# The seam between attention and the first factored feed-forward pass: input sums one group a step, chunk 0's weight sums one step later, last inputs through the input ring, one copy moved up

**Profiler page.** The page is one execution under the profiler, slowest core; times in us unless marked ns, Lnnn a source line. Parts: engine busy times, 40 slices in busy tenths (PEclk is TensorE's granted clock), DMA queues, the critical chain, the costliest instruction groups (busy, mean ns, idle before and its releaser), DMA issues.

```text
span 2552.6 us, 41729 instructions; the slowest of 8 cores (2536.2 to 2552.6 us)
## 1 busy us (share of the span) xinstructions
PE 2477.4 (97%) x12748; PEld 1159.1 (45%) x12748; DVE 1527.1 (60%) x3471; ACT 916.6 (36%) x1295; POOL 1111.3 (44%) x777
## 2 busy tenths in 40 slices
PE   7999999989999989999999999999999999999997
PEld 4444445443444434444444444444444444444443
DVE  4344444557776765676667665775677667574443
ACT  3443243323322443244234332552245325423410
POOL 0012112153436774577558621220577557653432
PEclk9999999999999999999999999999999999999999
DMA  9567668327979896888768666875467346544521
GB/s 192 114 151 146 127 107 155 102 71 198 245 222 190 204 240 155 216 213 226 162 220 239 215 177 212 202 173 178 167 192 229 141 172 201 168 175 136 168 85 72
DMA packets 150841, 444.05 MB, mean 174 GB/s; under 512 B 14592, under 2 KB 20736, under 8 KB 150624
## 3 DMA queue, kind: packets, MB, share of 16 engines
q1 hardware_dynamic: 120528, 386.85, 47.5%
q0 software_dynamic: 30096, 54.53, 17.4%
HBM read 397.03 MB, written 134.48 MB: 208 GB/s over the span
## 4 chain that ended last, share of the span: by engine, by line
PE 82%; DMA 6%; DVE 5%; issue 3%; POOL 2%; ACT 1%; DVEq 0%; SPq 0%; POOLq 0%; ACTq 0%
PE PS L544 30%; PE PS L651 24%; PE PS L579 6%; PE PS L465 5%; PE PS L420 4%; PE PS L408 4%; PE PS L441 4%; DMA A<-s_gu 3%; DMA s_gu<-A 2%; PE PS L398 1%; PE PS L499 1%; DVE NY L876 1%; DMA A<-wvt 1%; PE PS L707 1%; DVE BNS L845 1%
## 5 line engine op out<-in xcount | busy, mean ns | idle before, releaser
L544 PE MATMUL PS<-A 128*128 128x512 bf16 x4704 | 1031.8, 381 | 25.4 <-DMA A<-s_gu 14.4
L544 PEld LDWEIGHTS PS<-A 128*128 128x128 bf16 x4704 | 458.2, 98 | 596.4 <-issue 57.8
L651 PE MATMUL PS<-A 128*128 128x512 bf16 x3072 | 670.2, 379 | 0.0
L651 PEld LDWEIGHTS PS<-A 128*128 128x128 bf16 x3072 | 299.3, 98 | 355.8 <-issue 0.4
L1583 POOL TENSOR_TENSOR A<-A 128x512 bf16<-128x512 f32 x168 | 213.6, 1271 | 361.6 <-DVE A L1059 361.6
L1645 POOL TENSOR_TENSOR A<-A 128x1024 f32<-128x1024 f32 x63 | 148.5, 2357 | 441.6 <-DVE A L1140 321.7
L1266 ACT ACTIVATE A<-PS 128x512 bf16<-128x512 f32 (+5 forms) x246 | 174.2, 726 | 269.1 <-PE PS L408 107.3
L1568 POOL TENSOR_TENSOR A<-A 128x1024 f32<-128x1024 f32 x32 | 75.4, 2355 | 414.1 <-ACT A L1322 414.1
L1003 DVE SCALAR_TENSOR_TENSOR A<-PS,A 128x512 f32<-128x512 f32 x168 | 115.9, 690 | 186.9 <-PE PS L544 140.3
L1587 POOL TENSOR_TENSOR A<-A 128x512 bf16<-128x512 f32 x168 | 216.2, 1287 | 0.0
L1358 ACT ACTIVATE A<-PS 128x512 f32<-128x512 f32 x168 | 100.3, 597 | 292.7 <-PE PS L544 228.7
(11 more groups left out here) (135 smaller groups left out, 2661.6 us busy)
## 6 DMA issues: line engine op xcount, KB each, us to landing
A<-s_gu SPq DMA_DIRECT2D x144, 640.0 KB, 5.9
A<-s_gu SPq DMA_DIRECT2D x240, 256.0 KB, 5.5
A<-x_in SPq DMA_DIRECT2D x64, 512.0 KB, 11.7
A<-xa SPq DMA_DIRECT2D x64, 512.0 KB, 8.2
A<-xc SPq DMA_DIRECT2D x64, 512.0 KB, 5.8
s_gu<-A SPq DMA_DIRECT2D x48, 640.0 KB, 7.3
s_gu<-gu POOLq DMA_DIRECT2D x48, 512.0 KB, 12.2
xa<-A SPq DMA_DIRECT2D x32, 512.0 KB, 4.8
```

The lines of the kernel that those rows point to most:

```text
L544: ins = pe.matmul(b, A[:, w + cc * 128:w + (cc + 1) * 128], A[:, x + cc * 512:x + (cc + 1) * 512], start=(fresh and cc == 0), stop=(cc == ...
L651: ins = pe.matmul(b, A[:, H0 + hc * 1024 + t * 128: H0 + hc * 1024 + (t + 1) * 128], A[:, WD0 + hc * 1024 + dh * 512: WD0 + hc * 1024 + (d ...
```

**Starting point.**

| what | us |
|---|---|
| median of 3 runs | 2547.88 (2543.52 to 2548.55) |
| the profiled execution's own time | 2554.19 |
| its span, first to last instruction, slowest core (3) | 2552.6 |
| the other cores' spans | 2536.2 to 2550.6 |
| TensorE busy in the span | 2477.4 (97%) |
| VectorE, GpSimd, ScalarE busy | 1527.1, 1111.3, 916.6 |

**Reference program.**

```python
q, k, v = LN(x) @ Wq.T, LN(x) @ Wk.T, LN(x) @ Wv.T        # 1024 wide
out = softmax(causal(q k^T / 32)) @ v
x = x + LN(out)
gate, up = LN(x) @ wg.T, LN(x) @ wu.T                      # 3072 wide, weights int * 1/127
x = x + LN((silu(gate) * up) @ wd.T)
```

**Patch.** It touches six places, all at the seam:

1. Units 36 to 39 are loaded into the ring `XI`, like 32 to 35. Their loads are issued two by two in SyncE's steps 26 and 27 (before: four in step 25), after the ring's buffers are free.
2. `input_sums` runs one group a step, behind the residual adds of steps 26 to 29 (before: three behind 28 and one behind 29).
3. The first two weight chunks are loaded in SyncE's step 29 (before: 28).
4. `first_sums(0)` runs on VectorE in step 31, after the maximum of the scores (before: at the end of step 30).
5. `kappa(0, 0)` runs on ScalarE in step 31, ahead of the output of step 30 (before: in step 32 behind it); in step 32 `kappa(0, 1)` is ahead of `beta_gamma(0, 0)`. TensorE's `weighted(31)` is ahead of group 0's `m4`, and group 1's `m2` ahead of group 0's `m7` and `m6`.
6. The stores of the sums of chunks 0 and 1 are issued in SyncE's step 31, ahead of the last row's store (before: after it).

```diff
@@ def source(u)
-            if u < 36:
+            if u < 40:
                 return XI(u)
-            if u < 40:
-                return f32(112 + 4 * (u % 4))
             return XP(u % 8)
@@ TensorE, attention()
                 product(0, 1, "m5")
+                weighted(31)
                 pe.wait_ge(S["sig"], 1)
                 product(0, 0, "m4")
-                weighted(31)
@@ TensorE, gate_up_first()
-                    last_products(0, g - 1)
                     if g == 1:
                         product(0, g, "m2")
+                    last_products(0, g - 1)
@@ VectorE, attention()
                         dv.reduce_max(NM[:, n % 2:n % 2 + 1], PS[:, 0:nk], axis=AX.X, negate=True).then_inc(S["negmax"], 1)
+                    if n == 31:
+                        first_sums(0)
                     for t in X_ROWS.get(n, ()):
                         x_evac(t)
...
-                    if n == 30:
-                        first_sums(0)
@@ ScalarE, attention()
+                    if n == 31:
+                        kappa(0, 0)
                     if n == 32:
-                        kappa(0, 0)
+                        kappa(0, 1)
                         beta_gamma(0, 0)
-                        kappa(0, 1)
@@ GpSimd, attention()
                     po.tensor_tensor(out=XR(n), in0=Y(n), in1=XR(n), op=ALU.add).then_inc(S["xadd"], 1)
-                    if n in (28, 29):
-                        po.wait_ge(S["xst"], 40)
-                        for p in ((0, 1, 2), (3,))[n - 28]:
-                            input_sums(0, p)
+                    if 26 <= n < 30:
+                        if n == 26:
+                            wait_fill(po, ("V", 31, 1))
+                        input_sums(0, n - 26)
@@ SyncE, attention()
-                    if n == 25:
-                        wait_fill(sp, ("V", 31, 1))
-                        for f in range(4, 8):
+                    if n in (26, 27):
+                        for f in (2 * n - 48, 2 * n - 47):
+                            sp.wait_ge(S["xst"], f + 29)
                             xf_load(f)
-                    if n == 28:
-                        sp.wait_ge(S["xst"], 36)
+                    if n == 29:
+                        sp.wait_ge(S["xst"], 40)
                         sp.wait_ge(S["wraw0"], 16 * 24)
                         ...
                         first_chunk(3)
+                        first_store(0)
+                        first_store(1)
                     sp.wait_ge(S["xadd"], n + 1)
@@ SyncE, gate_up_first()
-                first_store(0)
                 for g in range(1, 24):
-                    first_store(g)
+                    if g > 1:
+                        first_store(g)
```

**After the run.** New time over old: 0.9961, so close to no change.

The kernel after takes 2539.01 us (median of 9 runs) against 2549.62 us for the kernel before beside it: ratio 0.9961, 95% interval 0.9951 to 0.9972, that is 9.9 us less (7.1 to 12.5). In a second set of runs on another chip the ratio was 0.9952 (0.9936 to 0.9967), 12.2 us less. The forecast was 12.3 us less, 2535.6 us, and its range of 2528 to 2546 holds the time.

A forecast was written before the change was run, and what follows sets the result against it. TensorE, busy 97% of the span, was taken as the bound, so gains had to come from its gaps or low-clock stretches. Terms -12.9 - 9.8 + 10.4 = -12.3 us from the median 2547.88 gave 2535.6 us, range 2528 to 2546.

The forecast's parts named there:

- Part 1, the cost, +10.4: Steps 27 and 28: VectorE waits for the late input loads, delaying `weighted(28)` by 8.8 us, plus 1.6 for TensorE's low clock.
- the 7 us that I had named as a sign of being wrong: Last input loads: the prediction is wrong if they land before 7 us or after 15 us of their store.
- Parts 2 to 5, -12.9: Seam from `weighted(30)` on: waits shrink or go, so `m1` of group 2 starts at 580.9 instead of 593.77.
- Cost if that cover were gone: the whole 5.4: Chunk 0's sums on VectorE in step 31: 5.4 us, mostly covered by `weighted(30)`; the whole is lost without that cover.
- the undisturbed output chain: VectorE's output chain without GpSimd's input sums beside it: 4.2 us, against 7.0 beside them in step 30.
- The wait for the silu: TensorE before `m7`, after `m4` moves behind `weighted(31)`: a new gap of 1.2 us, at 571.
- that for chunk 2's sums: TensorE before `m1` of group 2: products end at 580.0, the sums about 580.8, `m1` starts at 580.9.
- Part 6 and the pass, -9.8: Pass from `m1` of group 2: earlier stores cut 12.3 us of waits and low clock to 2.5.
- The pass bound by DMA: Rival: the pass gains only the 19.8 us by which its work starts earlier, giving 2538.5 us; chance 0.20.
- The sums in the chain: Rival: input sums overlap three more VectorE output chains, costing 8.4 us, giving 2544.0 us; chance 0.12.
- Hidden loads: Rival: the last input loads land 7.4 us after the store and cost only 4.2, giving 2529.4 us; chance 0.08.
- loads beside traffic at 16 us: Slower rival: the pair lands late, as loads beside weight casts did at 16.3 us; 2552.4 us at L = 17.9; chance 0.10.

**Why the prediction was right, and where its steps missed.**

- **Part 1, the cost, +10.4.** Shown. Two waits of VectorE, the second counted from the delayed store, and a low clock behind: 8.8 + 1.6 was forecast for the start and the end of `weighted(28)`, 7.7 + 1.8 came (529.3 - 521.6, then 544.1 - 534.6 = 9.5). The missing 1.1 is mostly the landing: 11.3 us from the store to the output's statistics in the mean of the cores instead of 11.75, which counts twice. Alone the part costs 8.2 us of time. One thing in the working was off without effect: on core 3 VectorE waits for the first load of the pair, some 9 us after the store, and then both tiles' statistics follow, 3.4 us (498.44 to 501.86), where I had the second load at 9.7 and 2.05 us behind it. And on cores 2 and 7 the first load was there 6.5 and 6.6 us after its store, under the 7 us that I had named as a sign of being wrong; the waits came all the same.
- **Parts 2 to 5, -12.9.** The size held (-13.0). One step of it failed: that chunk 0's sums cost 5.4 us wherever they stand ahead of the copies ("Cost if that cover were gone: the whole 5.4"). With the input sums spread they run in 1.6 us in step 30, and on seven cores no wait comes of it. Where the change has put them, they run beside the fourth group of input sums, from 560.45 to 564.95 on core 3, 4.5 us. The gap before `weighted(31)`, 0.8 us by my times (561.4 to 562.2), is 0.60, and 0.2 of it is theirs: with the sums in step 30 it is 0.36 to 0.40. A smaller thing: I took 4.2 us for the undisturbed output chain from a step in which it works on three columns; in the steps with one, it takes 3.7. The wait for the silu was forecast at 1.2 and is 1.25; that for chunk 2's sums at 0.9, and is 0.67.
- **Part 6 and the pass, -9.8.** It came to 4.7 to 8.9, by which traces are compared, so this term was too large. What it says of the kernel after is good: from `m1` of group 2 to the down product I left 2.5 us over the 129.5 of the products, and 2.4 and 3.6 came. What it says of the kernel before is core 3 of one execution, 141.8 us, where the means of its two traces are 140.8 and 137.8. And not all of it is the stores': with part 6 undone the pass was only 1.5 to 3.6 us longer in the traces. By the begin of the down product the whole comes to 6.8 to 12.4 us (733.2 or 729.6 less 720.8 or 722.8), so that the sum of 12.3 lies so near the time measured is in part luck.
- **The reach to the slowest core.** I took the cores as alike. After the change they are not: from the store to the output's statistics it is 10.0 to 12.5 us on different cores, twice, and the slowest core is the one that waited longest (core 1, 12.5 and 12.3). It is 3.8 us behind the mean of the cores at `weighted(29)` and 7.1 behind at the down product; the other half is its pass, with chunk waits of 4.5 us against 1.9 in the mean.
- **The rivals.** The pass bound by DMA: in time its 2538.5 is nearer to the 2539.0 measured than my 2535.6, so the time doesn't decide. The chunk waits do: it would have left 2.9 us more of them than my 2.5, and 1.9 and 2.8 came. Some load of the DMA engines is real, since spacing the down weights removes the last waits. The sums in the chain: on core 3 the third group of input sums ended at 550.42 and the chain began at 550.44, its first two-input operation at 552.26; the chains of steps 29 to 31 took 3.7 us each, so they missed each other. Hidden loads and loads beside traffic at 16 us did not come.

**What to carry to other kernels.**

A load that is tied to a new place in an issuing engine's list starts when that engine gets there, not when its buffer is free: here the ring's buffers were free about 20 us sooner, and one step earlier in the list is worth 5 to 8 us. Before a duration is used to price a moved operation, look at what ran beside it in that row and whether it will still be there. When two changes take away one gap, run each without the other.

**What the runs showed of the hardware.**

- VectorE's two-input operations beside GpSimd's sums: one of 128x1 takes 1.00 us instead of 0.16, and the four chunk sums 5.4 instead of 1.6. One chunk sum beside the residual add of 2.50 us took 2.57 instead of 0.42. The Trainium skill (SBUF — State Buffer, "Who interferes with whom") has it as a lock held for a whole instruction; the trace agrees, since the small operation waits as long as one of GpSimd's sums lasts (1.15 us) and not by its own size.
- Waits of 4.31 and 4.73 us leave TensorE at the low level for a while: the 16 turns behind each took 2.14 us and the product behind them 1.6 us more than at full clock. In the kernel with part 5 undone, waits of 2.61 us on two cores of one execution were followed by 12 matmuls in 2.75 us (core 0, granted clock 1.00) and in 4.44 us (core 3, granted clock 0.60 over the stretch); 2.37 us in the earlier trace rows had been followed by 12 in 4.44. The length of a wait alone doesn't tell.
